# Attention energies of a fused two-layer block: spread keys, 32-row strips, four banks at a time

## The chip, the cores and the metric

The kernel runs on the 8 cores of one Trainium2 chip. Each core takes 8 of the 64 batches and runs the same program, with no exchange between cores. Per core there are TensorE (PE; its weight loads are PEld), VectorE (DVE), ScalarE (ACT), GpSimd (POOL) and SyncE (SP), which run their own instruction streams and meet by semaphores. The metric is the device time of the slowest core, in microseconds (us).

## The reference, cut to what matters

Per core x is 512 rows (8 batches of 64) by 128, and the context is 8 batches of 128 rows by 128. All is float32. Six residual steps follow each other, each on a layer norm of x:

```
x = x + cross attention, one head (context as keys and values)
x = x + 3 layers of a gated linear recurrence
x = x + 8 experts, each on its 16 best tokens of a batch
x = x + attention, 16 heads of 8, context as keys/values, mask, softmax, fc
x = x + state-space block (256 channels, conv of 4 taps, scan)
x = x + 8 dense experts (128 -> 512 -> 128, gelu), top 2 of them weighted
```

The change is about the fourth step. Its core:

```
energy = einsum("nqhd,nkhd->nhqk", q, k)
energy = where(mask == 0, -1e20, energy)
attn = softmax(energy / sqrt(128), axis=3)
out = einsum("nhql,nlhd->nqhd", attn, v)
```

The projections of queries and keys are folded into one matrix (`w_qk`), so what the kernel multiplies with the raw context is a query of 128 rows (16 heads of 8).

## The kernel before, in words

There are four stages, with a barrier of all engines between them: `stage_cross0` (step 1), `stage_recurrence` (step 2), `stage_experts0` (step 3) and `stage_back` (steps 4 to 6 together).

In `stage_back` x is worked on in two halves of 256 rows (4 batches, `HALVES`, `TPH` = 2 tiles of 128 rows each). The order of the work on each engine comes from a planner: `back_order` lists tasks with an engine, a length and what they need, and `plan` places them one by one (a list schedule; tasks of the first half that are not the dense experts' get a bonus). Each engine then walks through the one list and does what is its own. Lengths in the list set only the order; the waits are semaphores.

The attention is cut into 16 units. A unit before is 8 heads of one batch: four matmuls, each of two heads (2 x 64 queries as stationary columns, 128 keys moving), into the four quarters of one bank. Since a pair of heads must not see the other heads' rows, the queries are spread first: `qd` holds for each batch and head a copy of the query in which only the 8 rows of this head are not zero. The zeros are written once, by POOL in `stage_recurrence` (tasks "zero"); the 8 rows are written in `stage_back` for each half by ACT and DVE in 8 instructions each (`spread_heads`, L1451 and L1453). Then for each unit:

- PE: one bf16 matmul adds the mask (L1314), four f32 matmuls add the energies (L1318);
- DVE: the row maxima of the four quarters (L1612, "top");
- ACT: four exponentials (L1479, "prob");
- PE: four transposes (L1330), then ACT or DVE, in turn, copies them out of the bank (L1486, L1618);
- PE: four matmuls with the values (L1343, "attend"); after all units of a tile DVE divides ("rows", L1625 and L1630).

Energies have two banks in turn. When a half has its rows, `z` is transposed (L1352) and multiplied (L1358), added to x, and the state-space block of that half follows: `e_x` (L1293), `project` and `gates` (L1372), the convolution, `drive_d` and `drive_c` (L1382), the scan, `e_out` (L1389, L1393). Then come the router (`f_x`, L1293 again, and `logits`) and the dense experts: per expert and half 12 matmuls up (L1425 to L1427, with the weight split in a high and a low part), gelu (L1542), 8 matmuls down (L1440) and the add (L1713). The low part of the weight (`w1_lo`) is made by POOL in `stage_back` (L1576), the high part by POOL in `stage_experts0` (L950).

Each float32 matmul of the program stands as two MATMUL and two LDWEIGHTS records in the trace; a float32r or bf16 one as one.

Of the kernel before, what the change touches and what calls it, by code (L numbers as in the profile page):

```python
# [37 lines left out]
HEADS, HD = 16, 8  # L38
# [51 lines left out]
class Chip:  # L90


    def __init__(self, nc, ctx):
# [27 lines left out]
        self.own = sb("own", [P, HEADS])  # L121
        self.mask_add = sb("mask_add", [P, 4, KV], BF16)
# [335 lines left out]
def recurrence_order():  # L458
# [50 lines left out]
    for k in range(B + 2):  # L509
        add("zero", 0, k, "POOL", 0.95, ("ix", 0, 0), ("zero", 0, k - 1) if k else None)  # L510
    filler = ("fold_w", "zero")
# [3 lines left out]
def stage_recurrence(chip):  # L515
# [5 lines left out]
    with ExitStack() as ctx:  # L521
# [146 lines left out]
        def _(pool):  # L668
# [12 lines left out]
            for what, l, u in ORDER:  # L681
                if what == "ix":
                    pool.wait_ge(sig_ready[1][u], l + 1)
                    nc.gpsimd.tensor_tensor(g[:, cols[u]], sig[:, 1, cols[u]], xc[:, cols[u]], ALU.mult).then_inc(ix_ready[u], 1)
                elif what == "zero":
                    if u < B:
                        nc.gpsimd.memset(chip.qd[:, u], 0.0)
                    else:
                        nc.gpsimd.memset(chip.v[:, HB * (u - B):HB * (u - B) + HB], 1.0)
# [59 lines left out]
def stage_experts0(chip):  # L749
# [8 lines left out]
    with ExitStack() as ctx:  # L758
# [176 lines left out]
        def _(pool):  # L935
# [11 lines left out]
            def round_weights(experts):  # L947
# [8 lines left out]
            round_weights(range(E1))  # L956

        @block.vector
        def _(dve):
# [45 lines left out]

            def prepare_heads():

                dve.wait_ge(chip.mask_in, 32)
# [40 lines left out]
def plan(tasks):  # L1049

    HOP, FIRST_HALF = 0.15, 12.0
    EXPERTS = "x_e", "x_hi", "x_lo", "up", "gelu", "down", "answers"
    after = {name: [] for name in tasks}
    for name, (_, _, needs) in tasks.items():
        for other in needs:
            after[other].append(name)
    way = {}  # L1060

    def way_of(name):
        if name not in way:
            way[name] = tasks[name][1] + max((way_of(other) + HOP for other in after[name]), default=0.0)
        return way[name]

    for name in tasks:
        way_of(name)
    rank = {name: way[name] + (FIRST_HALF if half_of(name) == 0 and name[0] not in EXPERTS else 0.0) for name in tasks}
    end, free, order = {}, {}, []  # L1070
    waiting = list(tasks)
    while waiting:
        starts = {}
        for name in waiting:
            engine, _, needs = tasks[name]
            if all(other in end for other in needs):
                starts[name] = max([free.get(engine, 0.0)] + [end[other] + HOP for other in needs])
        soonest = min(starts.values())
        name = max((n for n in starts if starts[n] <= soonest + 0.02), key=lambda n: rank[n])
        engine, length, _ = tasks[name]  # L1080
        free[engine] = end[name] = starts[name] + length
        order.append(name)
        waiting.remove(name)
    return order


PAIRS, UP = HEADS // 2, 4
UNITS = B * PAIRS // UP
HU = UNITS // HALVES
TPU = UNITS // TILES  # L1090
MOE_M = I1 // P


def half_of(name):
    what, k = name[0], name[1]
    return k // HU if what in ("energy", "top", "prob", "probT", "probT_copy", "attend") else k // TPH if what == "rows" else k


def back_order():
# [6 lines left out]
    def norm(st, u, *needs):  # L1106
        add(st + "stats", u, "DVE", 0.85, *needs)
        add(st + "rstd", u, "POOL", 0.9, (st + "stats", u))
        add(st + "norm", u, "DVE", 0.5, (st + "rstd", u))

    for u in range(HALVES):
        other = lambda what: (what, 0) if u else None

        norm("d_", u)
        add("d_x", u, "PE", 0.45, ("d_norm", u), other("q_copy"))
        add("x_copy", u, "ACT", 0.4, ("d_x", u))
        add("q", u, "PE", 0.5, ("x_copy", u))
        add("q_copy", u, "ACT", 0.4, ("q", u))
        add("spread_a", u, "ACT", 2.9, ("q_copy", u))
        add("spread_d", u, "DVE", 2.9, ("q_copy", u))  # L1120
    for k in range(UNITS):
        u, t = k // HU, k // TPU
        before = lambda what, n: (what, k - n) if k >= n else None
        add("energy", k, "PE", 1.1, ("spread_a", u), ("spread_d", u), before("prob", 2))
# [692 lines left out]
```

## Time and profile before

| | us |
|---|---|
| median of 3 runs (lowest to highest) | 269.34 (268.9 to 271.2) |
| span of the profiled execution, slowest core (core 0) | 266.4 |
| spans of the 8 cores | 260.1 to 266.4 |
| median of the runs less the span | 2.9 |
| PE, DVE, ACT, POOL busy (core 0) | 197.7, 136.5, 125.3, 48.6 |

The profiled execution's own device time is not listed apart from the three runs; what lies around the span is the last difference. The sums below are made on the span of core 0 and put over onto the median with that difference.

The page's slices show TensorE busy at nine tenths in the last quarter (the dense experts) and, broken by gaps, between about 120 and 196 us (attention and state-space block), and the granted clock at half speed in much of the first 90 us and in parts of the stretch from 120 to 200 us. Times in the rows are us from the first instruction of the core.

### The profile page before, as it was taken

Reading aid. Unit: us, or ns where it says so; the run is one execution under the profiler, and the core shown is the slowest. Engines: PE = TensorE matmul, PEld = TensorE weight load, DVE = VectorE, ACT = ScalarE, POOL = GpSimd, SP = SyncE. Lnnn points to the kernel's source line nnn. Section 1 sums busy time; section 2 is a strip of 40 time slices with the busy share of each in tenths; the row PEclk is TensorE's granted clock in tenths of the full one; section 3 lists DMA queues with packets and bytes.
Section 4 is the critical chain, followed back from the end, with each engine's and each line's share of the span. In section 5 each row is a group of like instructions: output and inputs, shape, how many; then the busy total and the mean of one; then the engine's idle time right before and its main releaser. Section 6 shows DMA issues by size and latency. Waiting matters only on the chain.

```text
span 266.4 us, 3727 instructions; the slowest of 8 cores (260.1 to 266.4 us)
## 1 busy us (share of the span) xinstructions
PE 197.7 (74%) x1270; PEld 171.4 (64%) x1276; DVE 136.5 (51%) x417; ACT 125.3 (47%) x327; POOL 48.6 (18%) x102
## 2 busy tenths in 40 slices
PE   6562527574534699982479999969449999999993
PEld 6240313242214599981469999968439999999993
DVE  1347497869454425225472437683654836464321
ACT  1341644859404023332586446752128845666550
POOL 2403193203030520003029200100220002000000
PEclk9986555557555569998586899997957999999998
DMA  6999999000000000000000000000000000000000
GB/s 142 280 332 328 331 326 331 18 0 0 0 0 0 0 4 0 2 0 0 0 0 4 0 0 2 0 1 2 0 0 0 2 1 2 0 14 10 0 2 20
DMA packets 2920, 14.36 MB, mean 54 GB/s; under 512 B 324, under 2 KB 1622, under 8 KB 2134
## 3 DMA queue, kind: packets, MB, share of 16 engines
q1 hardware_dynamic: 2342, 13.26, 15.3%
q10 hardware_dynamic: 560, 0.87, 1.4%
q8 instruction: 10, 0.16, 0.3%
q14 instruction: 8, 0.07, 0.1%
HBM read 13.86 MB, written 0.26 MB: 53 GB/s over the span
## 4 chain that ended last, share of the span: by engine, by line
PE 41%; DVE 5%; ACT 5%; issue 2%; POOL 0%; DVEq 0%; ACTq 0%; POOLq 0%
PE d_bk L1440 11%; PE d_bk L1318 5%; PE d_bk L1343 4%; PE d_bk L1382 3%; PE d_bk L1425 3%; PE d_bk L1427 3%; PE d_bk L1426 3%; PE d_bk L1330 3%; ACT c_qd L1451 2%; ACT d_prob L1479 1%; PE d_bk L1372 1%; DVE d_xc L1641 1%; PE d_bk L1293 1%; PE d_bk L1314 1%; PE d_bk L1305 1%
## 5 line engine op out<-in xcount | busy, mean ns | idle before, releaser
L1542 ACT ACTIVATE d_h<-d_bk,c_w 128x256 f32<-128x256 f32 x64 | 25.1, 476 | 17.2 <-PE d_bk L1427 17.2
L1440 PE MATMUL d_bk<-c_w,d_h 128*128 128x128 f32 x256 | 30.9, 275 | 0.0
L1440 PEld LDWEIGHTS d_bk<-c_w,d_h 128*128 128x128 f32 x256 | 29.7, 192 | 0.2 <-ACT d_h L1542 0.2
L1318 PE MATMUL d_bk<-c_ctx_t,c_qd 128*128 128x128 f32 x128 | 19.9, 307 | 3.8 <-ACT c_qd L1451 3.1
L1479 ACT ACTIVATE d_prob<-d_bk,d_negtop 128x128 f32<-128x128 f32 x64 | 18.1, 375 | 9.0 <-DVE d_negtop L1612 5.8
L1425 PE MATMUL d_bk<-d_fT_hi,c_w_hi 128*128 128x256 f32 x64 | 20.4, 318 | 0.4 <-ACT d_h L1542 0.4
L1318 PEld LDWEIGHTS d_bk<-c_ctx_t,c_qd 128*128 128x128 f32 x128 | 19.8, 222 | 1.0 <-issue 0.2
L1612 DVE TENSOR_REDUCE d_negtop<-d_bk 128x4 f32<-128x512 f32 x16 | 11.0, 690 | 17.6 <-PE d_bk L1318 17.4
L1427 PE MATMUL d_bk<-d_fT_hi,d_w_lo 128*128 128x256 f32 x64 | 18.5, 288 | 0.0
L1426 PE MATMUL d_bk<-d_fT_lo,c_w_hi 128*128 128x256 f32 x64 | 18.4, 288 | 0.0
L1713 DVE SCALAR_TENSOR_TENSOR c_x<-d_bk,d_comb,c_x 128x128 f32<-128x128 f32 x32 | 9.7, 346 | 16.9 <-PE d_bk L1440 16.9
L1343 PEld LDWEIGHTS d_bk<-c_v,d_probT 128*128 128x128 f32 x128 | 16.9, 204 | 0.1
L1343 PE MATMUL d_bk<-c_v,d_probT 128*128 128x18 f32 x128 | 16.5, 263 | 0.0
L596 PE MATMUL b_y<-b_h,c_w 128*128 128x256 f32 x12 | 7.3, 714 | 12.1 <-DVE b_h L734 12.1
L1330 PE MATMUL d_bk<-c_ident,d_prob 128*128 128x128 f32 x64 | 11.1, 302 | 3.6 <-DVE d_probT L1618 3.5
L596 PEld LDWEIGHTS b_y<-b_h,c_w 128*128 128x128 f32 x12 | 3.0, 311 | 16.0 <-DVE b_h L734 16.0
L1040 DVE TENSOR_TENSOR c_h<-c_silu,c_u 128x512 f32<-128x512 f32 x8 | 5.5, 688 | 14.9 <-PE c_u L879 14.8
L1425 PEld LDWEIGHTS d_bk<-d_fT_hi,c_w_hi 128*128 128x128 f32 x64 | 12.7, 198 | 0.7 <-issue 0.6
L1426 PEld LDWEIGHTS d_bk<-d_fT_lo,c_w_hi 128*128 128x128 f32 x64 | 12.6, 198 | 0.1
L1427 PEld LDWEIGHTS d_bk<-d_fT_hi,d_w_lo 128*128 128x128 f32 x64 | 12.6, 197 | 0.0
L1576 POOL TENSOR_TENSOR d_w_lo<-c_w,c_w_hi 128x512 fp32r<-128x512 f32 x8 | 9.8, 1271 | 13.8 <-DVE c_qd L1453 13.8
L1330 PEld LDWEIGHTS d_bk<-c_ident,d_prob 128*128 128x128 f32 x64 | 8.6, 160 | 4.3 <-issue 4.0
(273 smaller groups left out, 438.0 us busy)
## 6 DMA issues: line engine op xcount, KB each, us to landing
c_w<-ffn_w SPq DMA_DIRECT2D x2, 2048.0 KB, 22.1
c_gate<-ffn_gate SPq DMA_DIRECT2D x1, 2048.0 KB, 31.1
c_up<-ffn_up SPq DMA_DIRECT2D x1, 2048.0 KB, 36.5
c_down<-ffn_down SPq DMA_DIRECT2D x1, 2048.0 KB, 41.2
c_w<-pack SPq DMA_DIRECT2D x1, 1224.0 KB, 14.3
c_w<-pack ACTq DMA_DIRECT2D x1, 594.0 KB, 9.8
c_ctx_t<-ctxT SPq DMA_DIRECT2D x2, 256.0 KB, 7.6
c_ctx_n<-ctx SPq DMA_DIRECT2D x1, 512.0 KB, 11.0
```

The lines of the kernel that those rows point to most:

```text
L596: nc.tensor.matmul(batches(bank_y[u]), chip.weight("woT")[:, w], steps_of(h, u), start=True, stop=True).then_inc(y_ps[u], 1)
L1318: last = nc.tensor.matmul(e[:, i * KV:(i + 1) * KV], chip.qd[:, b, h0:h0 + 2, :].rearrange("p h q -> p (h q)"), chip.ctx_t[:, b * KV:(b + ...
L1330: last = nc.tensor.transpose(bank_t[:, i * P:(i + 1) * P], prob[:, k % 2, i, :], chip.ident[:])
L1343: last = nc.tensor.matmul(bank_o[:, cols:cols + 2 * VW], probT[:, k % 2, i * P:(i + 1) * P], chip.v[:, b, h0:h0 + 2, :].rearrange("p h f - ...
L1425: nc.tensor.matmul(bank, chip.w1_hi[:, e, inner], fT_hi[:, i % 2, :], start=True, stop=False)
L1426: nc.tensor.matmul(bank, chip.w1_hi[:, e, inner], fT_lo[:, i % 2, :], start=False, stop=False)
L1427: last = nc.tensor.matmul(bank, w1_lo[:, e, inner], fT_hi[:, i % 2, :], start=False, stop=True)
L1440: last = nc.tensor.matmul(bank_y[i % 2][:, t * D:(t + 1) * D], h[:, i % 2, m, t * P:(t + 1) * P], chip.w2[:, e * M + m, :], start=(m == 0) ...
L1479: last = nc.scalar.activation(prob[:, k % 2, i, :], bank_e[k % 2][:, i * KV:(i + 1) * KV], ACT.Exp, bias=negtop[:, k, i:i + 1])
L1542: nc.scalar.activation(h[:, i % 2, m, :], pair(bank_h[m // 2])[:, m % 2, :], ACT.Gelu, bias=chip.weight("b1")[:, e * M + m:e * M + m + 1]) ...
L1576: nc.gpsimd.tensor_tensor(w1_lo[:, k, :], chip.w1[:, k, :], chip.w1_hi[:, k, :].bitcast(F32), ALU.subtract).then_inc(w1_ready, 1)
L1612: nc.vector.tensor_reduce(negtop[:, k, :], bank_e[k % 2][:].rearrange("p (i k) -> p i k", k=KV), AX_X, ALU.max, negate=True).then_inc(negt ...
```

## The change

The keys are spread and not the queries. `kd` holds, for each batch, four copies of the context (j = 0 to 3); in copy j a row is kept only where it belongs to head j of the four heads of its strip of 32 rows (`own4`, the sum of `own` over the four strips). A unit is now four heads (one strip r) of both batches of a tile. All four units of a tile are computed together, by `energy` of this tile: four mask matmuls into four banks, then eight f32 matmuls, two batches g by four strips r. Each has 32 rows, 64 queries as stationary columns and 512 moving columns (4 heads x 128 keys), and goes to partitions 64g to 64g + 63 of bank r.

```diff
+        self.kd = sb("kd", [P, B, UP, KV])
+        self.w1_lo = sb("w1_lo", [P, E1, I1], F32R)
-        self.qd = sb("qd", [P, B, HEADS, S])
...
-    for k in range(B + 2):
-        add("zero", 0, k, "POOL", 0.95, ("ix", 0, 0), ("zero", 0, k - 1) if k else None)
+    for k in range(HALVES):
+        add("ones", 0, k, "POOL", 0.95, ("ix", 0, 0), ("ones", 0, k - 1) if k else None)
...
-                    nc.gpsimd.tensor_copy(chip.w1_hi[:, e, :], chip.w1[:, e, :])
+                    steps.done(nc.gpsimd.tensor_copy(chip.w1_hi[:, e, :], chip.w1[:, e, :]))
+                    nc.gpsimd.tensor_tensor(chip.w1_lo[:, e, :], chip.w1[:, e, :], chip.w1_hi[:, e, :].bitcast(F32), ALU.subtract)
...
+            def spread_keys(j):
+
+                nc.vector.tensor_scalar(chip.kd[:, :, j, :], chip.ctx_t[:].rearrange("p (b k) -> p b k", k=KV),
+                                        chip.own4[:, j:j + 1], None, ALU.mult)
...
+                elif e >= E0 - UP:
+                    spread_keys(e - (E0 - UP))
...
-        add("energy", k, "PE", 1.1, ("spread_a", u), ("spread_d", u), before("prob", 2))
+        if k % GROUPS == 0:
+            add("energy", t, "PE", 2.4, ("q_copy", u), before("prob", 1))
...
-        bank_e, bank_t, bank_o, bank_s = bk[0:2], bk[2], bk[3], bk[4]
-        bank_h, bank_y, bank_r = bk[0:2], bk[2:4], bk[4]
-        bank_xd, bank_pc, bank_go = bk[5], bk[6], bk[7]
+        bank_e, bank_t, bank_o = bk[0:4], bk[4], bk[5]
+        bank_d = bk[6:8]
+        bank_z = [bk[6], bk[4]]
+        bank_xe, bank_xd, bank_gc = [bk[6], bk[4]], bk[7], bk[6]
+        bank_h, bank_y, bank_r, bank_last = bk[0:2], bk[2:4], bk[5], bk[6]
...
-                    if k >= 2:
-                        pe.wait_ge(prob_ready, k - 1)
...
+                    if k:
+                        pe.wait_ge(prob_ready, GROUPS * k)
+                    for r in groups:
+                        nc.tensor.matmul(bank_e[r][:], chip.ident_b[:], chip.mask_add[:].rearrange("p j k -> p (j k)"),
+                                         start=True, stop=False, skip_group_check=True)
+                    for g in range(2):
+                        for r in groups:
+                            b, strip = 2 * t + g, slice(32 * r, 32 * r + 32)
+                            last = nc.tensor.matmul(bank_e[r][S * g:S * g + S, :], qT[strip, b // HB, (b % HB) * S:(b % HB + 1) * S],
+                                                    chip.kd[strip, b, :, :].rearrange("p j k -> p (j k)"), start=False, stop=(g == 1),
+                                                    skip_group_check=True)
...
-                    pe.wait_ge(d_added[1] if u == 0 else b2_added[0], 1)
+                    if u:
+                        pe.wait_ge(b2_added[0], 1)
+                    else:
+                        pe.wait_ge(z_ready, TILES)
```

`spread_heads` and the tasks that call it are gone. The lengths of nearly all tasks in `back_order` are new numbers, and `plan` adds a drain time by engine in place of one hop, so the order changes in many places. The second tile of the very last `down` goes to a bank of its own, so that its first tile can be added meanwhile.

How the order changes on the engines that the prediction speaks of. PE, start of `stage_back`, before (c_qd is the spread query, d_prob the exponentials, d_probT their transposes):

```order
L1293 MATMUL d_bk<-c_ident,c_xn 128x128 x2
L1314 MATMUL d_bk<-c_mask_add,c_ident_b 128x512
L1318 MATMUL d_bk<-c_ctx_t,c_qd 128x128 x4
L1314 MATMUL d_bk<-c_mask_add,c_ident_b 128x512
L1318 MATMUL d_bk<-c_ctx_t,c_qd 128x128 x4
L1305 MATMUL d_bk<-d_xT,c_w_qk 128x256
L1314 MATMUL d_bk<-c_mask_add,c_ident_b 128x512
L1318 MATMUL d_bk<-c_ctx_t,c_qd 128x128 x4
L1330 MATMUL d_bk<-c_ident,d_prob 128x128 x4
```

and the same place now:

```order
L1290 MATMUL d_bk<-c_ident,c_xn 128x128 x2
L1307 MATMUL d_bk<-c_mask_add,c_ident_b 128x512 x4
L1312 MATMUL d_bk<-c_kd,d_qT 64x512 x8
L1300 MATMUL d_bk<-d_xT,c_w_qk 128x256
L1324 MATMUL d_bk<-c_ident,d_prob 128x128 x8
L1338 MATMUL d_bk<-c_v,d_probT 128x18 x4
L1324 MATMUL d_bk<-c_ident,d_prob 128x128 x4
L1338 MATMUL d_bk<-c_v,d_probT 128x18 x4
L1307 MATMUL d_bk<-c_mask_add,c_ident_b 128x512 x4
L1312 MATMUL d_bk<-c_kd,d_qT 64x512 x8
```

The energies of four units now stand in one block, and the next block stands behind the transposes of three units and the "attend" of two.

POOL, in `stage_experts0`, before (c_w_hi is the rounded expert weight, c_w_lo the rest):

```order
L953 TENSOR_TENSOR c_selg<-c_sel,c_aff 128x512
L950 CAST c_w_hi<-c_w 128x512 x8
```

and now (the last two rows come eight times in all):

```order
L953 TENSOR_TENSOR c_selg<-c_sel,c_aff 128x512
L949 CAST c_w_hi<-c_w 128x512
L950 TENSOR_TENSOR c_w_lo<-c_w,c_w_hi 128x512
```

Eight subtractions have moved here from `stage_back`. On DVE in the same stage four instructions are new, each between two products of the experts:

```order
L1048 TENSOR_TENSOR c_h<-c_silu,c_u 128x512
L1008 TENSOR_SCALAR c_kd<-c_ctx_t,c_own 128x8x128
L1048 TENSOR_TENSOR c_h<-c_silu,c_u 128x512
L1008 TENSOR_SCALAR c_kd<-c_ctx_t,c_own 128x8x128
L1048 TENSOR_TENSOR c_h<-c_silu,c_u 128x512
```

They write the spread keys for all batches, one head index j each.

## Rows read from the trace of the kernel before

**Rows 1.** Windows table: length, busy time of five engines, clock, DMA share, GB/s.

```profile
120.50:196.00 75.50, 58.71 (x388) 53.73 (x394) 40.19 (x115) 36.93 (x106) 15.91 (x25) 0.85 0.00 1
```

**Rows 2.** Timeline (start, length) of DVE in the recurrence, first layer.

```profile
30.32 0.35 DVE L701 TENSOR_SCALAR b_loga<-b_sig,c_rate 128x256 f32<-128x256 f32 x1 [2.59 <-ACT b_sig L632]
...
33.44 2.33 DVE L701 TENSOR_SCALAR b_loga<-b_sig,c_rate 128x256 f32<-128x256 f32 x1
35.69 1.21 DVE L734 TENSOR_TENSOR_SCAN b_h<-b_decay,b_drive 128x260 f32<-128x260 f32 x1
36.82 1.45 DVE L712 TENSOR_SCALAR b_a<-b_a 128x256 f32<-128x256 f32 x1
```

**Rows 3.** Timeline of POOL: zeroing, rounding and splitting.

```profile
32.89 2.73 POOL L687 MEMSET c_qd<- 128x1024 f32 x3
...
40.89 1.09 POOL L689 MEMSET c_v<- 128x576 f32 x2
...
90.32 4.51 POOL L950 CAST c_w_hi<-c_w 128x512 fp32r<-128x512 f32 x8
...
138.24 9.85 POOL L1576 TENSOR_TENSOR d_w_lo<-c_w,c_w_hi 128x512 fp32r<-128x512 f32 x8 [13.82 <-DVE c_qd L1453]
```

**Rows 4.** Timeline of PE, start of the back stage.

```profile
130.63 1.91 PE L1318 MATMUL d_bk<-c_ctx_t,c_qd 128*128 128x128 f32 x8 [3.10 <-ACT c_qd L1451]
...
139.62 0.63 PE L1330 MATMUL d_bk<-c_ident,d_prob 128*128 128x128 f32 x4 [1.44 <-DVE d_probT L1618]
```

**Rows 5.** Timeline of PE, one attention unit at full clock.

```profile
165.46 1.05 PE L1318 MATMUL d_bk<-c_ctx_t,c_qd 128*128 128x128 f32 x8
166.35 0.60 PE L1330 MATMUL d_bk<-c_ident,d_prob 128*128 128x128 f32 x4
166.79 0.96 PE L1343 MATMUL d_bk<-c_v,d_probT 128*128 128x18 f32 x8
167.60 0.38 PE L1314 MATMUL d_bk<-c_mask_add,c_ident_b 128*128 128x512 bf16 x1
167.82 1.05 PE L1318 MATMUL d_bk<-c_ctx_t,c_qd 128*128 128x128 f32 x8
```

**Rows 6.** Timeline of PE: the marks of the path.

```profile
162.17 0.44 PE L1352 MATMUL d_bk<-c_ident,c_z 128*128 128x128 f32 x2
...
195.04 0.66 PE L1293 MATMUL d_bk<-c_ident,d_xi 128*128 128x128 f32 x2 [0.61 <-DVE c_x L1586]
...
200.55 0.56 PE L1425 MATMUL d_bk<-d_fT_hi,c_w_hi 128*128 128x256 f32 x1
```

**Rows 7.** Line L848 (durations, first and last start), then timeline of PE.

```profile
L848 PE MATMUL c_g<-c_sel,c_xn x8: 417/417/576, 89.3 to 91.0; 64*128 64x128 f32 x8
...
L848 PE MATMUL c_u<-c_sel,c_xn x8: 417/417/578, 90.3 to 92.0; 64*128 64x128 f32 x8
...
119.02 1.10 PE L900 MATMUL c_x<-c_y,c_selT 128*64 128x128 f32 x16 [0.34 <-ACT c_y L932]
```

**Rows 8.** Timelines of ACT and DVE: spread, exponentials, copy, maxima, norm.

```profile
126.75 3.42 ACT L1451 ACTIVATE c_qd<-d_qT,c_own 32x256 f32<-32x256 f32 x8
...
133.30 1.14 ACT L1479 ACTIVATE d_prob<-d_bk,d_negtop 128x128 f32<-128x128 f32 x4 [2.73 <-DVE d_negtop L1612]
...
164.64 0.60 ACT L1486 ACTIVATE d_probT<-d_bk 128x512 f32<-128x512 f32 x1 [0.57 <-PE d_bk L1330]
...
162.15 0.69 DVE L1612 TENSOR_REDUCE d_negtop<-d_bk 128x4 f32<-128x512 f32 x1
...
192.53 0.60 DVE L198 TENSOR_SCALAR d_xi<-c_x,c_mv,d_rstd 128x128 f32<-128x128 f32 x2 [0.29 <-POOL d_rstd L1565]
```

**Rows 9.** Windows table, the columns of rows 1.

```profile
141.30:148.30 7.00, 6.74 (x34) 6.85 (x36) 2.02 (x3) 2.64 (x9) 6.78 (x6) 0.55 0.01 4
```

**Rows 10.** Timelines of DVE and PE in the first experts.

```profile
104.59 0.69 DVE L1040 TENSOR_TENSOR c_h<-c_silu,c_u 128x512 f32<-128x512 f32 x1 [0.15 <-issue]
...
107.01 1.06 PE L867 MATMUL c_y<-c_h,c_down 128*128 128x128 f32 x8
```

More of the change, by code:

```diff
@@ L1059, in plan @@
             after[other].append(name)
+    whole = {name: length + DRAIN[engine] for name, (engine, length, _) in tasks.items()}
     way = {}
@@ L1063, in way_of @@
         if name not in way:
-            way[name] = tasks[name][1] + max((way_of(other) + HOP for other in after[name]), default=0.0)
+            way[name] = whole[name] + max((way_of(other) for other in after[name]), default=0.0)
         return way[name]
-    for name in tasks:
+    for name in reversed(list(tasks)):
         way_of(name)
-    rank = {name: way[name] + (FIRST_HALF if half_of(name) == 0 and name[0] not in EXPERTS else 0.0) for name in tasks}
-    end, free, order = {}, {}, []
+    rank = {name: way[name] + bonus(name) for name in tasks}
+    seen, free, order = {}, {}, []
     waiting = list(tasks)
@@ L1075, in plan @@
             engine, _, needs = tasks[name]
[L1076 to L1077 removed]
+            if all(other in seen for other in needs):
+                starts[name] = max([free.get(engine, 0.0)] + [seen[other] for other in needs])
         soonest = min(starts.values())
[L1079 removed]
+        name = max((n for n in starts if starts[n] <= soonest + slack), key=lambda n: rank[n])
         engine, length, _ = tasks[name]
[L1081 removed]
+        free[engine] = starts[name] + length
+        seen[name] = starts[name] + whole[name]
         order.append(name)
         waiting.remove(name)
[L1084 to L1088 removed]
+    return order, max(seen.values())
+GROUPS = HEADS // UP
+UNITS = TILES * GROUPS
 HU = UNITS // HALVES
[L1090 removed]
 MOE_M = I1 // P
+EXPERTS = "x_e", "x_hi", "x_lo", "up", "gelu", "down", "answers"
 def half_of(name):
     what, k = name[0], name[1]
[L1096 removed]
+    if what == "energy":
+        return GROUPS * k // HU
+    return k // HU if what in ("top", "prob", "probT", "probT_copy", "attend") else k // TPH if what == "rows" else k
 def back_order():
@@ L1141, in back_order @@
-        add("e_keep", u, "DVE", 0.5, ("e_norm", u))
-        add("e_xT", u, "ACT", 0.45, ("e_x", u))
-        add("project", u, "PE", 1.5, ("e_xT", u), other("scan"))
-        add("gates", u, "PE", 1.5, ("project", u), other("e_add"))
+        add("e_x", u, "PE", 0.25, ("e_norm", u))
+        add("e_keep", u, "DVE", 0.7, ("e_norm", u))
+        add("e_xT", u, "ACT", 0.5, ("e_x", u))
+        add("project", u, "PE", 0.87, ("e_xT", u), ("q_copy", 1), other("d_tanh"))
+        add("gates", u, "PE", 0.87, ("project", u), other("e_add"))
@@ L1316, in _ @@
[L1316 to L1320 removed]
+                    t, groups = k, range(GROUPS)
+                    pe.wait_ge(q_sb[t // TPH], 1)
```

257 lines of the change are left out of this document (108 added, 149 removed).

## The prediction, blind

> **What bounds the kernel now.** I read first the windows table by stage: between 120.5 and 196 us, attention and state-space block, PE is busy 58.7 of 75.5 us, DVE 40 and ACT 37 [rows 1]. So that stretch is PE's more than anyone's, but 17 us of it are waits, and the change works on both. Behind it (200.6 us on) the page's slices show PE at nine tenths to the end, in the dense experts, so whatever brings the first of their matmuls forward comes off the end.
>
> The timeline of PE then gives three marks: `z` of the first half at 162.17, `f_x` of the first half at 195.04, the first expert matmul at 200.55 [rows 6]. `z` needs tiles 0 and 1 of the attention, that is 8 of 16 units. It gives the parts of a unit, start to start: four energy matmuls 0.89, transposes 0.44, attend 0.81, mask 0.22, together 2.36 us at full clock [rows 5]. And it gives two waits: 3.10 us for ACT's spreading of the queries, and later 1.44 us for a copy on DVE [rows 4]; after that second gap the granted clock is 0.55 from 141.3 to 148.3 [rows 9], the lower of its two levels (1.2 and 2.4 GHz), so the same work takes up to twice as long.
>
> In the recurrence the DVE timeline shows something that belongs to this change too: a tensor_scalar that takes 0.35 us takes 2.33, then a scan 1.21 and another tensor_scalar 1.45 [rows 2], while POOL zeroes `qd` [rows 3].
>
> **The change, part by part** (on the profiled execution, span 266.4 us; the median of the runs is 2.9 above it).
>
> *Zeroing gone.* Eight memsets, 2.73 + 4.65 us of POOL, leave the recurrence; the first three cover the stalled instruction (33.44 to 35.77, memsets 32.89 to 35.62) [rows 2, 3]. The two memsets for `v`, 1.09 us together [rows 3], stay and move to 32.9, so they end near 34.0. The stalled instruction would then end near 34.3 and not at 35.77: 1.5 us; the next tensor_scalar falls from 1.45 to about 0.35: 1.1 more, for the second stream; the scan between them, 1.21, may get shorter as well. The layers behind are a chain through both streams. I take -2.5; ends 0 (if ACT's order gives it back) and -3.1 (with half a us from the scan).
>
> *POOL and DVE in the experts of step 3.* POOL now does 8 roundings and 8 subtractions from 90.3: 4.51 + 9.85 = 14.4 us, with the waits between them about 16 [rows 3], so until 106, well before the barrier near 120. As its pieces ran under cover in the back stage, taking them from there gives nothing. In this stretch DVE prepares constants with four wide tensor_scalars just before the product that starts at 104.59; PE wants it for 107.01, so it could start 1.6 us later [rows 10]. If each of the four waits for a POOL instruction as in the recurrence, at the length of one subtraction, 9.85/8 = 1.23 us [rows 3], that is 4.9, less 1.6 leaves 3.3. Ends 0 and +3.3; I take +0.5, since with two sorts of POOL work and waits between them most should slip in. The four new spreads of 1024 columns are on DVE between products that leave it some 2 us free each (PE takes 3 x 0.89 = 2.7 us per expert, DVE's product is 0.69) [rows 5, 10]: nothing, and if that cover were gone, their own length.
>
> *Energies.* This is the disputed price. A strip matmul has 512 moving columns, as many as four of the old ones, so 0.89 us alone [rows 5]; eight of them are 7.1 us per tile, with four masks 0.9: 8.0, against 4 x (0.89 + 0.22) = 4.4 before. Everything hangs on how many run side by side. No row shows strips of 32, but two show halves. In L900 the outputs go in turn to partitions 0 to 63 and 64 to 127, and 16 records take 1.10 us from start to end, about 0.055 each, where full ones go at 0.89/8 = 0.11 [rows 5, 7]: two at a time. In L848 the operands lie on 64 rows, first the lower then the upper, and the upper ones start at 90.3 while the lower ones start until 91.0 [rows 7]: also side by side, though they stand behind each other in the program. The ends are one at a time, 7.1, and eight at a time, 0.9. I take four, the product of the two factors seen: 1.8, with the masks 2.7 us per tile at full clock and 5.4 at half. The Trainium skill (TensorE: Matmul & The Clock Gate, Part 3, packing small matmuls) has a measured 3.07x for four row strips with 512 columns; by that the strips are 2.3 us and each tile 0.5 later, the end about 1.5.
>
> *First tile.* The query is ready where ACT's spreading starts, 126.75 [rows 8]. At half clock the energies end at 132.1; before, the first unit's ended about there (130.63 + 1.91 [rows 4]). So removing 3.1 us of wait gives nothing for unit 0, but units 1 to 3 come with it.
>
> *Cycle of a tile.* New wait: the next block of energies waits for all four exponentials of this tile, since it overwrites all four banks. From the end of one block: maxima 0.69, four times 1.14 exponentials, one copy on ACT 0.60 [rows 8], some 0.9 for hand-overs and for DVE's rows of the tile before, which stand ahead of a copy: 6.8 us, in which PE has 4 x (0.44 + 0.81) = 5.0 of transposes and attends. With 2.7 a tile takes 9.5. For the first, at half clock, PE needs 10 for those, about three units of them ahead of the next energies, so I take 8: energies of tile 1 at 140, of tile 2 at 149.5, ending 152.2; then transposes 0.44, two attends 1.6 and DVE's rows, estimated at twice a maximum, 1.4: `z` at 155.6 against 162.17 [rows 6]. **-6.6.**
>
> *From `z` to the experts.* `f_x` stood ready when its norm ended (192.53 + 0.60 [rows 8]) but started at 195.04 [rows 6], as it shared a bank with the second half's attention output. It now has its own and waits only for the last rows: -1.9. `project` and `gates` of the second half (8 records of 256 columns, 2 x 0.89 us [rows 5]) stand ahead of the first expert matmul and not between the experts, where they delayed the end; ahead of it PE waits from 195.04 to 200.55 anyway. They may fill that wait or lengthen it: ends 0 and -1.8, I take -0.9.
>
> **Sum:** -2.5 + 0.5 - 6.6 - 1.9 - 0.9 = -11.4: span 255.0, time **257.9**.
>
> **Rivals.**
> *Eight at a time.* For it: the two kinds of halves in rows 7 could combine freely. Energies fall 0.9 in a warm tile and 1.8 in the first: 3.6 by `z`, 254.3 us.
> *Two at a time.* For it: each row that shows it shows two. Strips 3.6 us: +1.8 for each of tiles 0 to 2 (the first at full price too, as its end may run at the higher clock): 263.3.
> *One at a time, slower.* The strips of a tile then cost 7.1 us, and tiles 0 to 2 lose 5.3 each: +15.9, 273.8. It decides when the strips take over 5.6 us (1.8 + 11.4/3), that is 1.3 at a time. Against it: rows 7.
> *The clock.* A block of energies is followed by a wait of about 2 us for the first exponential; if PE falls to half clock as after the 1.44 us gap, a lapse of 7.0 us at 0.55 costs 3.2 [rows 9]; in three tiles 9.6: 267.5. Against it: the transposes and attends of the tile before fill the later waits.
> *POOL in DVE's way.* The Trainium skill (SBUF — State Buffer, on the pair of ports that VectorE and GpSimd share) has it as an exclusive lock for a whole instruction, which speaks against moving POOL work beside DVE; the 2.33 us instruction agrees. The place is the preparation before 104.59, the price the +3.3 above, and a little on the spreads: 261 to 262.
>
> **Chances.** Forecast 0.60, eight 0.12, two 0.10, POOL in the way 0.06: faster by over 1% in all of these (1%, 2.7 us, is about what a measurement of this kernel can tell): 0.88. The clock, within 1%: 0.07. One at a time, slower: 0.05. The range goes from 251 (eight at a time, with both other gains at their ends) to 265 (two at a time, with half of the clash on top); out of it stay the last two cases and some of the edges.
>
> **What would show it.** Right: no tensor_scalar over 1.3 us in the recurrence; the eight strips of a warm tile within about 2 us from first to last start; `z` near 153 (the recurrence's gain is ahead of it), the first expert matmul 10 to 12 us earlier; the same length from there to the end. Wrong: strips that start 0.4 us apart, record by record; a granted clock near 0.5 in tiles 1 to 3; DVE tensor_scalars of over 1 us around 103; or the order holding back `e_x` or the convolution behind maxima and exponentials that now come in groups of four.

## The result, and the profile after

The change takes **267.47 us** (median of 19 runs, 265.91 to 268.3) against 268.53 us for the kernel before (19 runs, 267.22 to 271.2). The ratio is 0.9957 with a 95% interval of 0.9938 to 0.9977: a gain of 1.1 us, real, but under 1%. The forecast was 257.9 us, range 251 to 265. The rival called *the clock*, at 267.5 us and a chance of 0.07, names what happened, though not where and how it happened (see the point-by-point account). Some executions run several per cent slower, with a lower granted clock on one die or both, whatever the kernel: the medians here include them and the ratios leave them out (two of the five of `fill_gaps` below, whose others took 255.3 to 256.2 us, and one of the four of `late_lo`).

The profiled execution has a span of 265.7 us. From the page of the change (its head, PE's busy tenths, the granted clock in tenths):

```profile
span 265.7 us, 3566 instructions; the slowest of 8 cores (257.8 to 265.7 us)
...
PE   6482557684533899974698998969867999999994
...
PEclk9977555557555589996757575776959999999999
```

and the clock row of the kernel before:

```profile
PEclk9986555557555569998586899997957999999998
```

A slice is 6.6 us. In slices 21 to 30, attention and state-space block, PE is busy at six to nine tenths, eight or nine in most, and nothing looks wrong in that row. The clock row below it tells the rest: it swings between 5 and 7 in slices 21 to 28. On the kernel before, the profiled slowest core lost the clock at 142 us for 7 us, kept it from 149 to 179.5 us and lost it once more for 3.5 us. The windows show what that is worth.

Windows of the change on its slowest core; the first four are first `d_x` to `z` of the first half, `z` to `e_out`, `e_out` to the first expert matmul, and the rest; then four pieces inside the first. Columns as in the windows above, the clock third from the end:

```profile
core 4: us, PE busy (x) PEld busy (x) DVE busy (x) ACT busy (x) POOL busy (x), PEclk, DMA share, GB/s
122.60:159.70 37.10, 31.51 (x168) 20.37 (x168) 13.02 (x29) 14.86 (x52) 0.22 (x1) 0.64 0.00 1
159.70:189.50 29.80, 26.99 (x147) 21.69 (x148) 16.06 (x40) 12.68 (x37) 2.36 (x6) 0.71 0.00 1
189.50:200.70 11.20, 7.52 (x32) 5.54 (x30) 7.83 (x40) 3.50 (x8) 3.14 (x8) 0.70 0.01 1
200.70:265.70 65.00, 59.06 (x488) 57.40 (x486) 29.71 (x98) 36.65 (x91) 2.02 (x4) 1.00 0.02 5
128.50:132.00 3.50, 1.93 (x14) 0.71 (x6) 2.51 (x5) 2.19 (x9) 0.00 (x0) 0.94 0.00 0
132.00:142.00 10.00, 9.19 (x47) 6.23 (x48) 1.73 (x3) 2.92 (x10) 0.00 (x0) 0.52 0.00 0
142.00:146.00 4.00, 2.94 (x23) 2.63 (x21) 3.04 (x10) 3.40 (x13) 0.00 (x0) 0.93 0.03 6
146.00:155.00 9.00, 8.29 (x44) 5.68 (x44) 1.85 (x3) 1.93 (x7) 0.00 (x0) 0.50 0.00 0
```

The first two of them on the kernel before:

```profile
124.20:162.20 38.00, 31.42 (x204) 29.03 (x208) 17.43 (x45) 21.32 (x64) 10.06 (x9) 0.78 0.00 1
162.20:188.50 26.30, 23.10 (x162) 21.50 (x165) 16.27 (x38) 13.68 (x39) 2.35 (x6) 0.94 0.00 1
```

The last four of the change show the pattern: some 3.5 us at the full clock (2.4 GHz), about 10 us at half of it, in step with the tiles. In the half-clock pieces PE is over 90% busy, since the same work takes longer there.

PE's timeline in tile 1 of the change (start, length, instruction, idle before and who ended it) shows what happens around the fall:

```profile
137.71 1.87 PE L1307 MATMUL d_bk<-c_mask_add,c_ident_b 128*128 128x512 bf16 x4
139.51 2.01 PE L1312 MATMUL d_bk<-c_kd,d_qT 32*64 32x512 f32 x16
141.45 1.11 PE L1324 MATMUL d_bk<-c_ident,d_prob 128*128 128x128 f32 x4
142.35 1.96 PE L1338 MATMUL d_bk<-c_v,d_probT 128*128 128x18 f32 x16
144.28 0.66 PE L1324 MATMUL d_bk<-c_ident,d_prob 128*128 128x128 f32 x4
146.71 1.09 PE L1324 MATMUL d_bk<-c_ident,d_prob 128*128 128x128 f32 x4 [1.76 <-DVE d_probT L1591]
...
151.61 1.87 PE L1307 MATMUL d_bk<-c_mask_add,c_ident_b 128*128 128x512 bf16 x4
```

Masks and strips run at half clock, then it rises (four transposes 0.66 instead of 1.1 us). Then PE waits 1.76 us for a DVE copy, and behind the wait the transposes are at 1.09 us again. The copy is late because DVE does the rows of the tile before ahead of it:

```profile
144.35 0.52 DVE L1598 RECIPROCAL d_share<-d_bk 64x16 f32<-64x16 f32 x2 [0.84 <-PE d_bk L1338]
144.91 0.93 DVE L1603 TENSOR_TENSOR c_z<-d_bk,d_share 64x64 f32<-64x64 f32 x4
145.87 0.69 DVE L1591 COPY d_probT<-d_bk 128x512 f32<-128x512 f32 x1
```

**Where the time went, part by part**, by the starts of the same instruction on the slowest core of each profile (us). The last column is the change with its gaps filled, the first experiment below.

| part | before | forecast | change | gaps filled |
|---|---|---|---|---|
| start to recurrence | 23.0 | 0 | 24.1 | 23.9 |
| recurrence | 55.3 | -2.5 | 52.3 | 52.3 |
| experts of step 3 | 45.8 | +0.5 | 46.2 | 46.5 |
| first `d_x` to `z` | 38.0 | -6.6 | 37.2 | 29.0 |
| `z` to `e_out` | 26.3 | 0 | 29.7 | 26.8 |
| `e_out` to `f_x` | 6.5 | -1.9 | 4.7 | 4.7 |
| `f_x` to first `up` | 5.5 | -0.9 | 6.5 | 6.3 |
| first `up` to end | 65.9 | 0 | 65.1 | 65.0 |
| span | 266.4 | -11.4 | 265.7 | 254.5 |

The recurrence and the bank of `f_x` gave their gains. The attention gave 0.8 us instead of 6.6, and the stretch behind it lost 3.4 that the forecast did not have.

The table compares slowest cores, and core 0 of the kernel before was not typical: with core 3 it was one of two with the lapses at 142 and 179.5 us. The other six took 35.7 to 36.2 us from first `d_x` to `z` and 24.6 from `z` to `e_out`. Of the change's cores five took 36.0 to 37.7 us for the first, three (those whose clock fell later) 32.6 to 32.8, and all took 29.6 to 29.9 for the second. Seen from a typical core, the clock cost the change more than the table shows.

### The profile page after: what moved, and what is told of

Its sections match the earlier page's. It is cut to its first block, busy times and chain, and to the rows that moved or that the text cites. A ratio compares the mean times of both kernels' runs of the same rounds, so it can differ in the third digit from the quotient of the medians.

```text
span 265.7 us, 3566 instructions; the slowest of 8 cores (257.8 to 265.7 us)
## 1 busy us (share of the span) xinstructions
PE 202.2 (76%) x1212; PEld 161.4 (61%) x1212; DVE 134.5 (51%) x406; ACT 117.7 (44%) x311; POOL 41.4 (16%) x94
## 4 chain that ended last, share of the span: by engine, by line
PE 41%; DVE 7%; ACT 3%; issue 2%; POOL 1%; ACTq 0%; DVEq 0%; POOLq 0%
PE d_bk L1436 11%; PE d_bk L1338 5%; PE d_bk L1324 3%; PE d_bk L1373 3%; PE d_bk L1312 3%; PE d_bk L1418 3%; PE d_bk L1307 3%; PE d_bk L1419 2%; PE d_bk L1420 2%; DVE d_xc L1614 2%; PE d_bk L1364 1%; DVE d_probT L1591 1%; PE d_bk L1290 1%; DVE c_z L1603 1%; PE d_bk L1300 1%
## 5 line engine op out<-in xcount | busy, mean ns | idle before, releaser
L1436 PEld LDWEIGHTS d_bk<-c_w,d_h 128*128 128x128 f32 x256 | 29.6, 192 | 0.3 <-ACT d_h L1523 0.2
L1338 PEld LDWEIGHTS d_bk<-c_v,d_probT 128*128 128x128 f32 x128 | 21.3, 250 | 0.8 <-issue 0.7
L1338 PE MATMUL d_bk<-c_v,d_probT 128*128 128x18 f32 x128 | 20.3, 300 | 0.3 <-DVE c_z L1603 0.3
L1418 PE MATMUL d_bk<-d_fT_hi,c_w_hi 128*128 128x256 f32 x64 | 19.5, 305 | 0.7 <-ACT d_h L1523 0.7
L1324 PE MATMUL d_bk<-c_ident,d_prob 128*128 128x128 f32 x64 | 14.3, 364 | 6.6 <-DVE d_probT L1591 4.0
L1585 DVE TENSOR_REDUCE d_negtop<-d_bk 128x4 f32<-128x512 f32 x16 | 10.2, 683 | 16.6 <-PE d_bk L1312 16.6
L1324 PEld LDWEIGHTS d_bk<-c_ident,d_prob 128*128 128x128 f32 x64 | 10.1, 193 | 13.2 <-ACT d_prob L1460 6.8
L1420 PE MATMUL d_bk<-d_fT_hi,c_w_lo 128*128 128x256 f32 x64 | 17.8, 279 | 0.0
L1467 ACT ACTIVATE d_probT<-d_bk 128x512 f32<-128x512 f32 x8 | 4.8, 600 | 19.9 <-PE d_bk L1324 19.9
L1420 PEld LDWEIGHTS d_bk<-d_fT_hi,c_w_lo 128*128 128x128 f32 x64 | 12.0, 187 | 0.0
L1591 DVE COPY d_probT<-d_bk 128x512 f32<-128x512 f32 x8 | 5.5, 690 | 12.5 <-PE d_bk L1324 12.4
L589 PE MATMUL b_c<-b_xc,c_w 128*128 128x256 f32 x12 | 7.0, 700 | 4.9 <-DVE b_xc L722 4.9
## 6 DMA issues: line engine op xcount, KB each, us to landing
c_w<-ffn_w SPq DMA_DIRECT2D x2, 2048.0 KB, 20.2
```

The costliest lines, as they stand in the source:

```text
L1324: last = nc.tensor.transpose(bank_t[:, i * P:(i + 1) * P], prob[:, k % 4, i, :], chip.ident[:])
L1338: last = nc.tensor.matmul(bank_o[:, cols:cols + 2 * VW], probT[:, k % 2, g, 2 * p:2 * p + 2, :].rearrange("p j q -> p (j q)"), chip.v[:, 2 ...
L1418: nc.tensor.matmul(bank, chip.w1_hi[:, e, inner], fT_hi[:, i % 2, :], start=True, stop=False)
L1420: last = nc.tensor.matmul(bank, chip.w1_lo[:, e, inner], fT_hi[:, i % 2, :], start=False, stop=True)
L1436: last = nc.tensor.matmul(answer_bank(i, t), h[:, i % 2, m, t * P:(t + 1) * P], chip.w2[:, e * M + m, :], start=(m == 0), stop=(m == M - 1))
L1585: nc.vector.tensor_reduce(negtop[:, k, :], bank_e[k % 4][:].rearrange("p (i k) -> p i k", k=KV), AX_X, ALU.max, negate=True).then_inc(negt ...
```

## The experiments

My theory after the result: the mechanism of the change works, and the half clock of TensorE eats it. The rival: the tile is a chain (maxima, exponentials, transposes, copy, the wait for all four exponentials), and its length does not depend on PE's clock. The experiments ran in three groups, each on another chip and with runs of the kernel before beside it (medians 267.78 to 268.66 us). The ratios below are against those.

### Filling the gaps of the change

```
+ def keep_busy(n):                       # PE only; nothing reads this part of bank 6 between q(1) and z of the first half
+     for _ in range(n):
+         nc.tensor.matmul(bk[6][:, 0:256], chip.ident_b[:], mask_add[:, 0:2, :], start=True, stop=True)
  behind q(1):            + keep_busy(8)
  behind probT(4 * tile): + keep_busy(12)   # tiles 0 to 2
```

> The changed kernel with TensorE kept busy in gaps of the attention by matmuls whose result nothing reads: eight of 256 bf16 columns behind the second half's q, and twelve behind the first transposes of tiles 0 to 2, where the trace shows idle gaps of 1.5, 0.9 and 1.8 us. Clock theory (the shorter energies leave PE at the lower of its two levels for most of the attention, and this is where the gain went): the granted clock in tiles 1 and 2 rises from about 0.6 to over 0.85, z of the first half comes 3.5 to 5 us sooner on the slowest core (cores 3 and 5, which were at the full clock for longer, had it 4.3 us sooner after their first d_x), time 263 to 264. Rival (a chain of top, prob, transpose, copy and the wait for all four exponentials sets the tile, whatever PE's clock): the clock rises as well, but z moves by less than 1 us, time 267 or, if the fillers stand in the way, 268 to 269.

Measured: **256.19 us**, ratio 0.9548 (0.9485 to 0.961). 44 matmuls that compute nothing make the kernel 11.3 us faster than without them (4.1% by the ratios). Its tile 1, in the same view as above (L1296 are the fillers, the other lines stand 10 or 11 lower in the code than in the change):

```profile
135.99 1.02 PE L1317 MATMUL d_bk<-c_mask_add,c_ident_b 128*128 128x512 bf16 x4
136.94 1.11 PE L1322 MATMUL d_bk<-c_kd,d_qT 32*64 32x512 f32 x16
...
140.36 0.66 PE L1334 MATMUL d_bk<-c_ident,d_prob 128*128 128x128 f32 x4
140.85 1.47 PE L1296 MATMUL d_bk<-c_mask_add,c_ident_b 128*128 128x256 bf16 x12
142.79 0.63 PE L1334 MATMUL d_bk<-c_ident,d_prob 128*128 128x128 f32 x4 [0.46 <-DVE d_probT L1602]
...
145.47 1.02 PE L1317 MATMUL d_bk<-c_mask_add,c_ident_b 128*128 128x512 bf16 x4
```

Everything is at the full clock, and from one block of masks to the next it is 145.47 - 135.99 = 9.5 us, which is the cycle of the forecast. Its windows by the same marks (`d_x` to `z`, to `e_out`):

```profile
122.70:151.70 29.00, 27.38 (x213) 19.00 (x214) 13.29 (x30) 15.13 (x52) 0.21 (x1) 0.88 0.01 1
151.70:178.40 26.70, 23.00 (x148) 19.09 (x146) 15.67 (x39) 12.40 (x36) 2.35 (x6) 0.87 0.00 1
```

`z` is 29.0 us behind the first `d_x` instead of 37.1. The theory holds, and the gain is larger than the 3.5 to 5 us that I had written down, which came from cores that lost the clock only later. The rival falls: `z` moved by 8 us with PE's clock, and not by less than 1.

### The same in the kernel before

```
  before.py:  behind d_x(1):   + keep_busy(14)     # the wait of 3.10 us
              behind energy(3): + keep_busy(10)     # the wait of 1.44 us
```

> The kernel before, with fillers of the same kind (bf16, 256 columns, nothing reads them) in its two gaps at the start of the attention: fourteen in the 3.10 us before the first energies, ten in the 1.44 us behind the fourth. This gives what the change is worth with the clock taken out on both sides. Its slowest cores (0 and 3) fell back to half clock at 141 us and once more at 180, its others only before 140; with the fillers all should have the full clock from 131 on, z of the first half 3 us sooner than on the undisturbed cores (from first d_x to z 33 instead of 36 us, and 38 on the slow ones), the slowest core near 257, time 259 to 261. The change with its gaps filled (256.2) is then better by 3 to 5 us. Rival (the change has no worth beside the clock, the fillers are worth 11 us in either kernel): 256 to 257.

Measured: **263.74 us**, ratio 0.9812 (0.9781 to 0.9843). The 259 to 261 us was missed, though not in the attention: `z` came 33.1 us behind the first `d_x`, as expected (33). The slowest core lost the clock further on, just ahead of the experts (the 5s in slices 29 and 30 of its page), where it took 13.3 us from `e_out` to the first `up` instead of 12.0:

```profile
PEclk9686575555555559999599999999557999999999
```

So with the gaps at the start of the attention filled on both sides the change is worth 263.74 - 256.19 = 7.5 us (2.7% by the ratios, as the two ran on different chips): less than the 11.4 of the forecast, as the kernel before can also be improved, but some seven times what it shows without fillers. The two sides are not filled alike: here it is two gaps, in the change those of three tiles.

### Fillers in one gap only, and fillers where there is no gap

```
  fill_first:  only keep_busy(8) behind q(1)
  fill_middle: keep_busy(12) behind the second attend of tiles 0 and 1, none in the gaps
```

> The changed kernel with only the first eight fillers, behind q of the second half; the gaps before the second transposes of each tile (1.8 us) are left. If the clock that is high once stays high through those gaps, as in the kernel before, time about 257; if each tile's own gap brings it down again, as the profile of the change shows (high for 3 us in every 13.6), the time is within 1.5 us of the change, 266 to 267. Forecast: in between, tile 0 at the full clock and 262 to 265.

> The changed kernel with twelve fillers each in tiles 0 and 1, but behind the second attend of a tile, where PE is busy without a gap; the gaps stay. If a gap in PE's work is what brings the clock down, it is half as before and the fillers only cost: 24 times 0.21 us is 5 us, time 270 to 272. Rival (it is that the shorter energies leave PE mostly weight loads and too few moving columns, gap or not): the clock is high for most of the two tiles, 24 times 0.11 us is 2.6 us of cost, time 259 to 264.

Measured: 263.14 us (0.9765 to 0.9844) and 267.4 us (0.9953 to 1.0086). The clock rows of their pages, first the one gap filled:

```profile
PEclk9986575557555589997789575867959999999999
```

then the fillers between the gaps:

```profile
PEclk9987555575555589996757777777956999999999
```

With one gap filled the first high stretch lasts at least 6.6 us on every core (13 us on three), where on four of the change's cores it is 3.4. In each later tile the clock comes down again, so the wait of one tile is not repaired by the tile ahead. In the other kernel the fillers ran at half clock (12 in 2.73 us), and the high stretch behind them grew from 3 to 7 us per tile. It went on through the gap of 1.77 us and ended only behind it:

```profile
147.59 0.63 PE L1334 MATMUL d_bk<-c_ident,d_prob 128*128 128x128 f32 x4 [1.77 <-DVE d_probT L1603]
148.06 0.96 PE L1348 MATMUL d_bk<-c_v,d_probT 128*128 128x18 f32 x8
```

These are full-clock lengths; the next transposes, at 149.00, take 1.09. The longer stretches paid for the fillers and for nothing more: my forecast (270 to 272) was too high, the rival's (259 to 264) too low. Matmuls of one kind are worth 11 us in the gaps (44 of them) and nothing beside them (24).

### Shortening the gap by order

```
  behind the plan: rows of tile t are moved behind the copy of the next tile's first transposes (DVE)
```

> The changed kernel, no fillers, with DVE's rows of tiles 0 and 1 behind the copy of the next tile's first transposes instead of ahead of it; TensorE's order is the same. The copy then comes about 1.5 us sooner and PE's gap of 1.76 us shrinks to 0.9 or so in tile 1. If the length of that gap is what brings the clock down, the high stretches get longer and the time is 262 to 265; if any gap of this kind does (rival), or the clock does not come up again in a tile anyway, the time is 266.5 to 267.5; z of the first half waits 0.7 us longer for its rows.

Measured: 267.04 us (0.992 to 0.9992). The gap halves as said, and the clock falls all the same (transposes 0.66 ahead of it, 1.07 behind it):

```profile
143.62 0.66 PE L1328 MATMUL d_bk<-c_ident,d_prob 128*128 128x128 f32 x4
145.15 1.07 PE L1328 MATMUL d_bk<-c_ident,d_prob 128*128 128x128 f32 x4 [0.88 <-DVE d_probT L1595]
```

What stays open is what brings the clock down: whether it is the idle time in the gap, or that this stretch has too little work for PE since the energies shrank from 3.6 to 1.1 us and what is left of a tile is mostly transposes and attends of 18 columns. Filling a gap changes both, and the longer high stretches of the fillers beside the gaps speak for a share of the second; these runs do not part them.

### How many strips run side by side

The kernel with its gaps filled, and the eight strips in another order:

```
- for g in range(2):
-     for r in groups:
+ for r in groups:
+     for g in range(2):
```

> The changed kernel with the gaps filled (so the clock is high) and the eight strips of a tile in another order: the two batches of a row strip behind each other, then the next row strip. There the eight strips take 1.1 us from first start to last end, all eight side by side. If matmuls only overlap when neighbours in the program are on other rows, it is 2 us (four pairs, two on the same rows one after the other but on other columns: half the overlap); if rows and columns combine freely it stays at 1.1 us and the time at 256. Forecast: 1.1 us.

Measured (one execution): 255.75 us, and the strips of a tile again take 1.11 us:

```profile
136.50 1.11 PE L1322 MATMUL d_bk<-c_kd,d_qT 32*64 32x512 f32 x16
```

Eight strips (16 records) in 1.11 us, where one alone has the columns for 0.89 [rows 5]: all eight side by side, in either order.

### The two small terms: the recurrence, and POOL beside DVE

```
  zeros_back:  + eight memsets of 128x1024 on POOL in the recurrence (over kd and w1_lo, both written later)
  lo_back:     w1_lo = w1 - w1_hi on POOL in the attention, as before, not in the experts of step 3
```

> The changed kernel with eight memsets of 1024 columns put back on POOL in the recurrence, over buffers that are written later anyway. If the zeroing was what made the recurrence 3.0 us shorter (52.3 against 55.3 us from its first matmul to the first of the next stage), the recurrence is at 55.3 again, the first DVE tensor_scalars take 2.3 and 1.4 us, and the time is 270.4. Rival (the new planner's order or POOL's two remaining memsets explain it): recurrence at 52 to 53, time 267.5.

> The changed kernel with the eight subtractions for w1_lo back on POOL in the attention, as before, instead of the experts of step 3. If POOL was in DVE's way in the experts, the 0.50 us wait of the down matmuls for c_h near 105 us goes and that stage is 0.5 to 0.7 us shorter; in the attention the subtractions now stand in the way of DVE's maxima and copies by up to as much. Forecast: experts stage -0.6, attention 0 to +1, time 267 to 268. Rival (POOL's subtraction in the attention costs nothing): 266.9.

`zeros_back`: 270.75 us (1.0042 to 1.018). DVE's timeline has the three long instructions of [rows 2] again, to the hundredth, and the window of the recurrence is 55.3 us long (second fence):

```profile
34.73 2.33 DVE L703 TENSOR_SCALAR b_loga<-b_sig,c_rate 128x256 f32<-128x256 f32 x1
36.98 1.21 DVE L736 TENSOR_TENSOR_SCAN b_h<-b_decay,b_drive 128x260 f32<-128x260 f32 x1
38.11 1.45 DVE L714 TENSOR_SCALAR b_a<-b_a 128x256 f32<-128x256 f32 x1
```

```profile
24.30:79.60 55.30, 28.27 (x60) 14.92 (x60) 38.01 (x82) 30.58 (x85) 15.91 (x27) 0.53 0.41 137
```

In the change the same three take 0.69, 0.68 and 0.26 us. The zeroing is shown to cost 3 us in the recurrence.

`lo_back`: 266.98 us (0.993 to 0.9995), which the interval does not part from the change. In the profiles the experts take 45.5 us instead of 46.2 (medians of the eight cores 45.4 and 46.2; before 45.4). The attention takes 37.7 instead of 37.2, which lies within the spread of the change's own cores. The change has the clash in the experts' stage, where DVE prepares constants of one or two columns beside POOL's subtractions of 1.27 us:

```profile
100.63 1.22 DVE L1025 SCALAR_TENSOR_TENSOR c_tap_bias<-c_w 128x1 f32<-128x1 f32 x1
...
102.53 1.24 DVE L1029 TENSOR_SCALAR c_half_b<-c_w 128x2 f32<-128x2 f32 x1
```

with POOL's instruction at the same place, and the second DVE instruction in the kernel before, where POOL does nothing then:

```profile
102.47 1.27 POOL L950 TENSOR_TENSOR c_w_lo<-c_w,c_w_hi 128x512 fp32r<-128x512 f32 x1
```

```profile
103.37 0.16 DVE L1023 TENSOR_SCALAR c_half_b<-c_w 128x2 f32<-128x2 f32 x1
```

PE waits for the product behind them:

```profile
105.31 1.16 PE L866 MATMUL c_y<-c_h,c_down 128*128 128x128 f32 x8 [0.50 <-DVE c_h L1048]
```

### project and gates of the second half

```
+ project(1) needs up(0, 0); weightsT(0) needs up(0, 1)      # in the plan: order only
```

> The changed kernel with project and gates of the second half ordered behind the first expert's up matmuls, and the transpose of the expert weights behind the second's. If these eight matmuls at half clock (3.5 us) and the convolution ahead of the expert weights on DVE (a wait of 1.8 us) delay the experts, the first up matmul comes 3.5 to 4 us sooner and the end 2 to 3 us sooner, 265. Rival (what stood ahead now stands inside the experts, where PE is full, and only the wait for the weights was loss): first up 3.5 us sooner, up to the end 2 us longer, 266 to 267.5.

Measured: 267.67 us (0.9958 to 1.0032), no gain. From `z` of the second half to the first `up` it is 8.9 us instead of 10.2, and not 3.5 less, as PE then waits for DVE's splitting of the first expert's input; from there to the end it is 66.9 us instead of 65.1. PE's timeline of this kernel:

```profile
198.75 0.58 PE L1418 MATMUL d_bk<-d_fT_hi,c_w_hi 128*128 128x256 f32 x1 [2.46 <-DVE d_fT_lo L1649]
...
201.47 2.86 PE L1364 MATMUL d_bk<-d_zT,c_w 128*128 128x256 f32 x8
```

and of the change:

```profile
197.51 3.50 PE L1364 MATMUL d_bk<-d_zT,c_w 128*128 128x256 f32 x8 [0.66 <-ACT d_zT L1474]
200.65 0.47 PE L1418 MATMUL d_bk<-d_fT_hi,c_w_hi 128*128 128x256 f32 x1
...
204.21 0.33 PE L1403 MATMUL d_bk<-c_ident,d_comb 128*128 128x128 f32 x1 [1.79 <-DVE d_comb L1673]
```

In the change the eight matmuls run ahead of the experts at half clock, and the clock is up right behind them (the first twelve `up` matmuls take 1.8 us). Here the twelve run at half clock, 2.7 us, and the eight stand between the experts with 2.86. The wait of 1.79 us for the expert weights is gone, and it was worth nothing: both orders end after 75 to 76 us from `z` of the second half.

### Faster versions

```
  fill_late:    fill_gaps, and from tile 3 on keep_busy into bank 0: 6 behind each probT and attend(12),
                16 behind d_out(1), 4 behind f_x(0), 5 behind e_x(1)
  late_weights: fill_late; expert weights ahead of convolve(1) on DVE, weightsT(0) behind up(0, 1)
  late_lo:      late_weights and lo_back
```

> The changed kernel with the fillers of fill_gaps and more behind them: six behind each of the transposes of tile 3 and behind its first attend, sixteen behind the second half's d_out, four and five behind f_x and e_x. With fill_gaps the clock still fell to half at 168 and at 184 us, where drive_d and drive_c (3.8 and 2.7 us) and project and gates of the second half (3.8 us) ran. At the full clock these take 1.9, 1.9 and 1.9, so e_out comes 2 to 2.7 us sooner and the first expert matmul 1.5 to 2 more: time 251.5 to 253. Rival (ACT and DVE, not PE, set this part: tanh, convolution, scan): under 1 us, 255.5 to 256, or slower by the fillers that stand in the way.

> The kernel with all fillers (fill_late) and the weights of the experts ahead of the second half's convolution on DVE, their transpose behind the second expert's up matmuls. With fill_late PE waits 1.95 us for that transpose right behind the first up matmuls, and on five of eight cores the clock is down for 7 us after it. If both go: 2 us for the wait and up to 1 us for the clock, 251 to 252. Rival (the exponentials and gelus of ACT set the pace of the experts there, the wait returns in another place): 253.5 to 254.

> The kernel of late_weights with w1_lo back on POOL in the attention. Without fillers this brought the experts of step 3 from 46.2 to 45.5 us and gave the 0.6 us back in the attention (267.0 against 267.5). If the attention at the full clock has DVE more on its path, it gives back more: 0.5 us slower than late_weights; if not, 0.6 us faster.

Measured: 254.02 (0.9427 to 0.9482), 254.3 (0.9446 to 0.9584) and 253.27 us (0.9359 to 0.9494): some 5% faster than both kernels, and not to be told apart. `fill_late` by the marks of the table, from `z` on:

```profile
150.40:175.70 25.30, 22.69 (x179) 19.28 (x178) 15.60 (x39) 12.41 (x36) 2.35 (x6) 1.00 0.00 1
175.70:185.50 9.80, 8.40 (x56) 6.23 (x54) 7.70 (x41) 3.40 (x8) 3.23 (x8) 1.00 0.01 2
185.50:252.10 66.60, 60.53 (x486) 58.84 (x486) 30.10 (x99) 36.84 (x91) 2.01 (x4) 0.97 0.02 5
```

Against `fill_gaps` the first of these windows gives 1.4 us and the second 1.3; the last takes 1.7 back, since on this core the clock falls once in the experts, behind the wait for the expert weights. `late_weights` takes that wait away, and its slowest core waits for gelu instead, the rival of its expectation:

```profile
190.51 0.55 PE L1440 MATMUL d_bk<-d_fT_hi,c_w_hi 128*128 128x256 f32 x1 [2.24 <-ACT d_h L1545]
```

## Why the prediction was wrong, point by point

- **The difference between span and time, 2.9:** mis-sized. In every execution on record since, it is 1.7 to 1.9 us, so the forecast and the rivals' times stand some 1.1 us too high. The start to the recurrence, 1.1 us longer in the table, is no effect of the change: it goes from 20.2 to 24.1 us over the change's eight cores.
- **Zeroing gone, -2.5:** right. 3.0 measured, inside the ends 0 and -3.1, and shown by putting it back.
- **POOL in the experts, +0.5:** right in kind and about in size. The stage is 0.3 us longer than before on the slowest cores and 0.8 longer by the medians of the eight. The Trainium skill (SBUF — State Buffer, on the shared pair of ports) calls the lock exclusive for a whole instruction; a DVE instruction on two columns at 1.24 us beside a POOL one of 1.27 agrees, where without it the length is 0.16. In the attention of `lo_back` and of the kernel before, the same subtractions lengthen nothing: DVE's maxima and copies out of the banks beside them keep their 0.69 us.
- **Energies, 2.7 us a tile at full clock:** mis-sized on the safe side. 136.94 + 1.11 - 135.99 = 2.1 us at full clock, 3.8 at half where I had 5.4. I multiplied the two factors of two seen in [rows 7]; rows and columns of the array give four and two. The rival *eight at a time* was right on this term, and the masks, one per bank, now cost as much as the strips. The Trainium skill (TensorE: Matmul & The Clock Gate, Part 3) has 3.07x for four row strips, which I weighed, and 6.32x for nine tiles in rows and columns, which I did not. Here it is 8 x 0.89 / 1.11 = 6.4x for eight.
- **First tile and cycle, `z` 6.6 us sooner:** this step failed. `z` was to come 31.4 us behind the first `d_x` and came after 37.2. Its cycle of 9.5 us has the transposes and attends at full clock for every tile but the first. At the full clock that is what was measured, 9.5 and 9.1 us, and `z` came after 29.0 us. In the change itself the cycle is 151.61 - 137.71 = 13.9 us at the mixed clock, 4.4 too long. I had DVE's rows ahead of the copy in the sum, as time (in 0.9 us with the hand-overs; they alone are 1.5); I did not ask what that wait does to PE, although [rows 9] showed the lower clock behind a wait of 1.44 us. And I argued against the rival of the clock that transposes and attends fill the later waits. They fill them before the first transposes of a tile, not behind them, and the timeline above shows the gap there. That rival's working (three lapses of 3.2 us from [rows 9]) gives 267.5 and the change took 267.47, but that near a hit is partly luck: its wait stands behind the energies and the one in the timeline behind the first transposes, the lapses are about 10 us long each, the last of them beyond `z`, the energies were cheaper, and 1.1 us of it is the difference above.
- **`z` to `e_out`, 0:** wrong by +3.4, by the same cause. It was no term of my sum: I had taken the stretch behind `z` as untouched. The state-space block shares it with tiles 2 and 3, the clock is 0.71 in it where the kernel before had 0.94 (its window from 162.2 to 188.5 us), and with the gaps of tiles 0 to 2 filled it takes 26.8 us, near the 26.3 of that core. That is not the whole of it: six cores of the kernel before took 24.6 us there, and the change with the clock up all through (`fill_late`) takes 25.3.
- **`f_x` waits for its bank, -1.9:** right, 6.5 to 4.7 us. It now waits 2.08 us for its norm.
- **project and gates ahead, -0.9:** wrong by its sign at the place (+1.0) and paid back behind it (-0.8, they no longer stand between the experts): 0 in all. Eight matmuls cost 3.50 us there, at half clock, and not the 1.8 that I priced at full clock.

A rule bears on this that the forecast had not weighed: the Trainium skill (TensorE: Matmul & The Clock Gate, on how the gate oscillates in real kernels) describes a loop that waits for a DMA once per tile and starts each tile cold. The windows of the change agree in the pattern, with 0.52 and 0.93 in turn; the waits here are for DVE and at most 1.76 us long, shorter than that loop's.

## What to carry to other kernels

When a change makes PE's part of a loop shorter and leaves the wait in each turn, price the loop twice, at the full and at the half clock, before believing the gain, and look at the clock of each turn and not at the busy share. A wait that costs nothing by itself can cost the work behind it double; 44 matmuls that nobody reads, placed in those waits, got back 11 us here, and 24 beside them nothing. And before moving work on POOL, look at what it will stand beside: its subtractions held up small DVE instructions for their whole length in the experts, and none of DVE's maxima and copies in the attention.

## What the runs showed of the hardware that I had not expected

- Eight f32 matmuls of 32 rows, 64 columns of outputs and 512 moving columns run side by side on TensorE in 1.11 us, whichever of rows or columns changes first.
- One gap of 0.88 us per tile was followed by the lower clock just as one of 1.76 us was; with twelve fillers in the gap and 0.46 us of it left, the clock stayed up. Behind a longer high stretch it fell only 1.4 us after a gap of 1.77 us.
- Cores with the same program differ: three of the change's eight had a mean clock of 0.794 to 0.796 and were done at 257.8 to 259.6 us, the other five one of 0.761 to 0.772 and 261.7 to 265.7. The time is that of the slowest, so a marginal clock is counted at its worst.
